# Placement of transfers, and of each group's first context products, in a two-layer attention and expert kernel

### What does this kernel compute?

```python
x = x + L0_xattn(layernorm(x), ctx, mask, Wq, Wk, Wv, Wo)   # softmax(q k^T / sqrt(128)) v, then Wo; 8 kv heads
x = x + L0_ffn(layernorm(x))                                # ternary inputs and weights, 256 x 256
x = x + L1_xattn(layernorm(x), ctx, Wq, Wk, Wv, Wo, gq, gk) # the same with rmsnorm of q and k; 16 kv heads
x = x + L1_ffn(layernorm(x))                                # 64 experts, top 6 of them, and 2 shared ones
```

### Which lines change?

Transfers and one third of the context products move; the arithmetic stays the same. `keep` stores a quarter of a half's queries, `load_N` loads the context for the products, `spread` stores and reloads the reciprocals of the softmax sums that `take_o` (L942) multiplies with, and `clear` zeroes one piece of `token_rows` where it zeroed eight (a seventh of them) at once.

```diff
@@ queries_phase @@
                 if rms:
+                    pool.wait_ge(st_s, H)
                     for tile in range(BUFS):
                         ahead.load_r(pool, r_in, 0, tile)
...
-                ahead.load_T(sp, ctxT_in[0])
-                if not rms:
-                    ahead.load_mask(sp, mask_in[0])
-                sp.wait_ge(padded, 1)
-                ahead.load_N(sp, ctxN_in[0])
-
                 def keep(s):
...
+                ahead.load_T(sp, ctxT_in[0])
+                if not rms:
+                    ahead.load_mask(sp, mask_in[0])
                 for s in range(NG):
                     keep(s)
+                sp.wait_ge(padded, 1)
+                ahead.load_N(sp, ctxN_in[0])
@@ attention_phase @@
                 spread(NB - 2, 3)
+                spread(NB - 1, 0)
                 if load_shared:
                     sp.wait_ge(ctxT_split, 3 * NB)
                     sp.wait_ge(ctxN_split, 3 * NB)
                     load_shared(sp)
-                for g in range(4):
+                for g in range(1, 4):
                     spread(NB - 1, g)
+                if load_shared:
+                    sp.wait_ge(shared_in, 32 * SHARED)
...
-                    for b in range(NB - 1):
-                        pool.wait_ge(scores_taken, SLOTS_B * b + 1)
-                        following.clear(pool, b, NB - 1)
+                    for i in range(following.pieces):
+                        pool.wait_ge(scores_taken, SLOTS_B + 4 * i)
+                        following.clear(pool, i)
...
-                def rest(b, u):
+                def products(b, u, thirds):
                     for g in range(4):
                         i = u - (GROUP_LAST[g] + PRODUCT)
-                        if 0 <= i < NT:
+                        if i in thirds:
                             for j in range(TB * i, TB * (i + 1)):
                                 context_product(b, g, j)
+
+                def rest(b, u):
+
+                    products(b, u, range(1, NT))
                     if 2 <= u < TILES_B + 2:
                         for c in range(3):
                             turn(b, 3 * (u - 2) + c)
...
                             rest(b - 1, u + TILES_B)
                         rest(b, u)
                         if lag:
+                            products(b - 1, u + TILES_B, (0,))
+                        products(b, u, (0,))
+                        if lag:
                             projections(b - 1, u + TILES_B)
                         projections(b, u)
...
                         rest(NB - 1, u)
+                        products(NB - 1, u, (0,))
                         projections(NB - 1, u)
@@ attention_layer, load_shared @@
                     sp.dma_start(sd[0:FC, h], a["wd"][ROUTED + h]).then_inc(shared_in, 16)
-                sp.wait_ge(shared_in, 32 * SHARED)
```

More of the change, by code:

```diff
@@ L588, in attention_phase @@
 def attention_phase(k, tag, rms, X, xnT, ident, identR, part, ahead, qd, Bw, sc_rows, ctxT_in, ctxN_in, mask_in, r_in,
-                    following, routing, load_shared, spent, rden_d):
+                    following, routing, load_shared, shared_in, spent, rden_d):
     nc = k.nc
@@ L1405, in zeros, with clear @@
         pool.memset(self.zero[:], 0.0).then_inc(self.zeroed, 1)
-    def clear(self, pool, part, parts):
-        if part == 0:
+    def clear(self, pool, i):
+        if i == 0:
             pool.wait_ge(self.zeroed, 1)
-        for i in range(self.pieces * part // parts, self.pieces * (part + 1) // parts):
-            lo, hi = self.WIDTH * i, min(self.WIDTH * (i + 1), self.rows.shape[1])
-            pool.dma_start(self.rows[:, lo:hi], self.zero[:, 0:hi - lo]).then_inc(self.cleared, 16)
+        lo, hi = self.WIDTH * i, min(self.WIDTH * (i + 1), self.rows.shape[1])
+        pool.dma_start(self.rows[:, lo:hi], self.zero[:, 0:hi - lo]).then_inc(self.cleared, 16)
     def wait(self, sp):
@@ L2218, in attention_layer @@
                 first[0].close()
-        routing = load_shared = None
+        routing = load_shared = shared_in = None
         if experts:
@@ L2232, in load_shared @@
                     sp.dma_start(sd[0:FC, h], a["wd"][ROUTED + h]).then_inc(shared_in, 16)
-                sp.wait_ge(shared_in, 32 * SHARED)
         attention_phase(k, t, rms, X, xnT, ident, identR, part, ahead, qd, Bw, sc_rows, a["ctxT"], a["ctxN"], a["mask"],
-                        r_rows, following, routing, load_shared, [s for _, sems in spent for s in sems], rden_d)
+                        r_rows, following, routing, load_shared, shared_in, [s for _, sems in spent for s in sems], rden_d)
         rest.close()
```

### Where does the old version spend its time?

One profiled execution on the slowest core, in us unless ns is written; L12 is line 12 of the kernel. 1 busy time (PEld: TensorE's weight loads), 2 busy tenths in 40 slices (PEclk: granted clock), 3 DMA queues, 4 the chain that ended last, 5 costly groups with the idle time before them and its releaser, 6 DMA issues. The chain is left out here.

```text
span 2063.8 us, 35834 instructions
## 1 busy us (share of the span) xinstructions
PE 1936.5 (94%) x10539; PEld 1642.8 (80%) x10539; DVE 1517.3 (74%) x4525; ACT 1283.5 (62%) x3102; POOL 509.3 (25%) x835
## 2 busy tenths in 40 slices
PE   6699999999999999999898999999999998999992
PEld 6588888888888877888677888888888886777661
DVE  5388878888887698877547888888888865555554
ACT  4377777767766587888447777777777762222220
POOL 0100000000000277776202213223223212233331
PEclk9899999999999999999999999999999999999996
DMA  5716515515510220010408566576566433999994
GB/s 183 299 61 225 190 51 217 202 51 206 209 32 13 90 94 24 24 57 4 139 34 216 159 173 172 156 182 171 157 181 171 130 105 89 264 311 314 306 301 162
DMA packets 142451, 316.08 MB, mean 153 GB/s; under 512 B 22154, under 2 KB 88074, under 8 KB 133450
## 3 DMA queue, kind: packets, MB, share of 16 engines
q1 hardware_dynamic: 107946, 162.73, 26.5%
q0 software_dynamic: 34336, 151.32, 23.3%
HBM read 221.87 MB, written 92.08 MB: 152 GB/s over the span
## 5 line engine op out<-in xcount | busy, mean ns | idle before, releaser
L912 DVE TENSOR_TENSOR l_e_lo<-l_T,l_e_hi 128x512 fp32r<-128x512 f32 (+3 forms) x624 | 368.4, 618 | 192.8 <-ACT l_e_hi L1052 192.7
L1052 ACT ACTIVATE l_e_hi<-l_T 128x512 fp32r<-128x512 f32 (+1 forms) x624 | 317.6, 581 | 308.9 <-PE l_T L750 308.8
L750 PE MATMUL l_T<-ident,l_E 128*128 128x128 f32 (+1 forms) x2496 | 301.4, 270 | 4.1 <-DVE l_e_lo L912 3.8
L1044 ACT ACTIVATE l_E<-l_E,l_negm 128x512 f32<-128x512 f32 (+1 forms) x416 | 298.2, 729 | 10.2 <-DVE l_negm L896 10.1
L750 PEld LDWEIGHTS l_T<-ident,l_E 128*128 128x128 f32 (+1 forms) x2496 | 276.2, 140 | 19.7 <-issue 9.4
L734 PE MATMUL l_S<-l_ctxT_hi,l_q_hi 128*128 128x512 f32 (+3 forms) x624 | 267.9, 429 | 20.4 <-DVE l_mx L890 17.7
L764 PE MATMUL l_O<-l_e_hi,l_ctxN_hi 128*128 128x384 f32 (+1 forms) x704 | 250.5, 356 | 22.9 <-DVE xnT L942 20.1
L766 PE MATMUL l_O<-l_e_hi,l_ctxN_lo 128*128 128x384 f32 (+1 forms) x704 | 242.6, 345 | 0.0
L765 PE MATMUL l_O<-l_e_lo,l_ctxN_hi 128*128 128x384 f32 (+1 forms) x704 | 242.2, 344 | 0.0
L1643 ACT ACTIVATE s_sq<-s_ps 128x512 f32<-128x512 f32 (+1 forms) x364 | 215.7, 599 | 38.8 <-PE s_ps L1551 13.4
L736 PE MATMUL l_S<-l_ctxT_hi,l_q_lo 128*128 128x512 f32 (+3 forms) x624 | 238.0, 381 | 0.0
(11 more groups left out here) (303 smaller groups left out, 3894.7 us busy)
## 6 DMA issues: line engine op xcount, KB each, us to landing
token_rows<-zero POOLq DMA_DIRECT2D x56, 1024.0 KB, 13.4
ex_wgu<-in_wgu SPq DMA_DIRECT2D x101, 352.0 KB, 5.1
ex_wd<-in_wd SPq DMA_DIRECT2D x101, 192.0 KB, 6.8
l_side<-r_rows POOLq DMA_DIRECT2D x32, 564.1 KB, 4.6
ex_rows<-token_rows SPq DMA_DIRECT2D x101, 128.5 KB, 7.0
l_ctxT_raw<-in_ctxT SPq DMA_DIRECT2D x16, 722.0 KB, 4.6
l_ctxN_raw<-in_ctxN SPq DMA_DIRECT2D x16, 704.0 KB
l_rden_b<-rden_rows SPq DMA_DIRECT2D x48, 192.0 KB, 3.3
```

The source lines that it names most:

```text
L750: ins = pe.transpose(T_ps[c][0:w, 128 * j:128 * j + rows], E[0:rows, buffer_of(b, t), lo:lo + w], ident[0:rows, 0:rows])
L912: dve.tensor_tensor(e_lo[:, TB * c:TB * c + n, at:at + rows], T_ps[c][:, 0:128 * n].rearrange("p (j q) -> p j q", j=n)[:, :, 0:rows], e_hi ...
L1044: act.activation(E[0:rows, buffer_of(b, t), lo:lo + w], said, ACT.Exp, bias=negm[0:rows, t:t + 1], accum_out=den[0:rows, kk, c:c + 1]).the ...
L1052: act.activation(e_hi[:, TB * c:TB * (c + 1), at:at + rows], T_ps[c][:, :].rearrange("p (j q) -> p j q", j=TB)[:, :, 0:rows], ACT.Copy).th ...
```

### How fast was the old version?

| | before |
|---|---|
| median of 3 runs | 2064.93 us |
| profiled execution: its time, its span | 2065.57 us, 2063.8 us |
| busy share of TensorE, VectorE, ScalarE, GpSimd | 94%, 74%, 62%, 25% |
| mean granted TensorE clock | 0.983 |
| clears of `token_rows` in all | 56 of 1024 KB |
| issued between 60 and 112 us: clears | 8, 20.2 us to landing (median) |
| issued between 60 and 112 us: loads of `l_q_raw` from `q_rows` | 3 of 192 KB, 24.3 us to landing |
| SyncE issues the mask's load, the first `l_q_raw` load | at 77.95 us, at 78.66 us |
| ScalarE converts the first loaded queries for VectorE (L848) at | just before 101.4 us |
| stretch 75 to 80 us: DMA share, rate | 1.02, 317 GB/s |
| stretch 85 to 90 us: DMA share, rate | 1.03, 426 GB/s |

### Did it help?

Faster: a run takes 2.4% less time than it did.

The changed kernel takes 2017.18 us (median of 4 runs, 2016.19 to 2017.91) against 2065.61 us of the kernel before, measured beside it. The ratio is 0.9763, with a 95% interval of 0.9742 to 0.9785: faster, by 48.4 us.

What follows compares the result with a forecast made beforehand. TensorE, busy 94% of the span, was taken as the bound, with gains only where it stands still: 16 + 2.5 + 15 + 5, some 38 us off 2065, less 1 us for later transfers, gives 2028 us, range 2014 to 2046.

Steps and rivals of the forecast that it cites:

- The products: Both attention stages: context products wait 20.1 us in 39 pieces for VectorE; moved behind the transposes, 14 to 17 us gained.
- part would return as waits of the transposes: Both attention stages: the transposes' low halves are ready at nearly the same moment, so 14 to 17 us of 20.1 counted.
- some 3 us of TensorE: Both attention stages: the transposes take some 3 us, behind which VectorE's taking of the group before is long done.
- The clears: Start of layer 0's attention: starting clears one batch later and spread removes nearly all of TensorE's 16 us wait.
- 2.5 us of lost clock: Layer 0's attention start: granted clock 0.50 during the stall and 2.4 us after, then 0.74; about 2.5 us come back.
- The query stage of layer 1: TensorE waits 6.1 us for a staging buffer whose store stands behind context and r loads; stores first gain about 5 us.
- Later loads: Transfers that now come later cost 1 us; in the strongest contrary case, r and context loads cost 10 us at attention's start.

### Why was the prediction right in its direction and short by a quarter?

The kernel was forecast to fall from about 2065 to 2028 us, within 2014 to 2046 us, and came to 2017.2 us against 2065.6 us. The mechanisms named were the right ones. One was given little more than half its size, one was given 5 us too much, and one small one was not seen; that the time still fell inside the range owes something to luck, as these two errors have opposite signs: with the 5 us as well it would have ended near 2012 us, below the range.

**The main cause.** The 48 us are two halves of about the same size. The first third of each group's context products now stands behind the transposes, so that TensorE no longer waits for VectorE to take the group before out of PSUM: with that move alone the kernel took 2042.4 us against 2068.7 us, 26.3 us less. And transfers that TensorE was waiting for no longer stand behind others: with these moves alone the kernel took 2042.8 us, 25.8 us less. The two differences are taken from runs in which the kernel before took 2068.7 us, the 48.4 us from runs in which it took 2065.6 us; as ratios, 0.9878 and 0.9876 multiply to 0.9756, and the changed kernel has 0.9763 (0.9742 to 0.9785).

**The products: right mechanism, counted at 14 to 17 us, measured at 26 us.** This is the term of the sum that was mis-sized. The list of TensorE's waits in the kernel before has the products waiting 20.1 us in 39 pieces for VectorE to take the group before. The forecast took this idle time as all that the 64 groups lose. Two stretches of TensorE's timeline show what is missing (start, duration, instruction, idle time before it). Before:

```profile
412.56 0.35 PE L735 MATMUL l_S<-l_ctxT_lo,l_q_hi 128*128 128x420 f32 x1
412.76 0.35 PE L736 MATMUL l_S<-l_ctxT_hi,l_q_lo 128*128 128x420 f32 x1
413.54 0.44 PE L764 MATMUL l_O<-l_e_hi,l_ctxN_hi 128*128 128x384 f32 x1 [0.43 <-DVE xnT L942]
```

After:

```profile
374.36 0.35 PE L738 MATMUL l_S<-l_ctxT_lo,l_q_hi 128*128 128x420 f32 x1
374.55 0.35 PE L739 MATMUL l_S<-l_ctxT_hi,l_q_lo 128*128 128x420 f32 x1
374.84 1.50 PE L753 MATMUL l_T<-ident,l_E 128*128 128x128 f32 x12
376.10 0.45 PE L767 MATMUL l_O<-l_e_hi,l_ctxN_hi 128*128 128x448 f32 x1
```

A matmul here lasts 0.35 us but the next one starts 0.19 us after it: they overlap. Before a wait, the last one runs out, and its 0.16 us of tail count as busy. The idle time that the trace names is 0.43 us; from start to start it is 0.78 us where it would be 0.19 us, so 0.59 us are lost. Over layer 0 the interval before a first third was 0.64 us in the mean (0.71 us in the median), and before the second and last thirds 0.19 us. That is 0.45 us for a group and 1.8 us for a batch of four, where each batch became 1.9 to 2.0 us shorter. Over both layers the part above 0.19 us adds up to 30.7 us, 3.3 us of it in one piece in the last batch (below); of that, 1.8 us stay in the last batch with the products alone moved, and 1.6 us return as waits of the transposes, which leaves 27.3 us, near the measured 26.3 us. The waits that the list shows in layer 0 come to only 8.7 us in 23 pieces; it leaves out groups whose wait was hidden in the tail.

The Trainium skill, "TensorE: Matmul & The Clock Gate", section "Wait — 56ns, not 53.3ns?", gives 215.7 ns from start to start for back-to-back matmuls of 512 columns at the higher clock; the trace has 0.23 to 0.24 us from start to start for 128x512 matmuls, a little more than that. Each of these matmuls lasts 0.39 us in the trace, so the pitch is not the duration.

That part would return as waits of the transposes was right, and counted about rightly: their waits for VectorE's low halves grew from 3.8 to 6.8 us, in the kernel with the products alone to 5.4 us. In the timeline of the kernel before VectorE does those low halves before it takes the sums (the low half ends at 412.95 us, the taking begins at 412.87 us and ends at 413.48 us, the last score matmul ends at 413.11 us), so that the transposes could start without the wait that held the products. The forecast gave the transposes some 3 us of TensorE; the 12 of one tile take 1.3 us from their start to the first product (374.84 to 376.10 us). That is still longer than the 0.5 us by which the taking ends later than the low half, so nothing in the sum hung on it.

**The clears: counted at 18.5 us, measured at 16.0 us (13.7 us in the traces).** The forecast was that nearly all of the 16.0 us stall would go, and 2.5 us of lost clock with it. With the clears alone moved, the kernel took 2052.7 us against 2068.7 us. By the traces the first batch is 13.7 us shorter, which is the stall's fall from 16.0 to 2.4 us and nothing more: the 2.5 us for the clock did not come back. VectorE's steps for the first tiles behind the stall (`l_negm`, once for each tile) show it. Before, at a granted clock of 0.50 from 100 to 105 us and 0.74 from 105 to 110 us:

```profile
103.72 0.15 DVE L896 TENSOR_REDUCE l_negm<-l_mx 128x1 f32<-128x3 f32 x1
...
113.85 0.16 DVE L896 TENSOR_REDUCE l_negm<-l_mx 128x1 f32<-128x3 f32 x1
```

With the clears alone moved, at 0.80 from 90 to 95 us, 0.86 to 100 us and 1.00 behind:

```profile
92.62 0.16 DVE L896 TENSOR_REDUCE l_negm<-l_mx 128x1 f32<-128x3 f32 x1
...
102.77 0.16 DVE L896 TENSOR_REDUCE l_negm<-l_mx 128x1 f32<-128x3 f32 x1
```

Two tiles took 10.1 us in both. TensorE did not set the pace there: from 90 to 100 us, with the clears moved, ScalarE was busy all the time and TensorE for 7.4 of 10 us. The forecast also took later start and spreading as one thing: with the clears in bursts of 8 or 9 MB again, but each one batch later, the kernel took 2016.9 us, as fast as the changed one. What cost the stall was one burst just ahead of one load, not bursts.

**The query stage of layer 1: counted at 5 us, measured at 6.9 us.** From the start of the stage to the start of attention the trace has 93.3 us before (994.3 to 1087.6) and 86.4 us after. VectorE's wait of 6.9 us for the store that frees the staging buffer is gone. No run moved these transfers alone. With the products alone moved, the stage took 93.7 us, with the clears alone 93.5 us, and with all transfers moved but not the products 86.3 us, so that it was the transfers.

**The last batch: in the sum only as one piece of the products' wait, 6.0 us.** From the moment at which VectorE adds the seventh batch's result of layer 1 to `x` to the same for the last batch, the trace has 60.4 us before and 54.4 us after. Some of these 6.0 us are the products' steady gain, 1.7 us for a whole batch. The rest is a transfer. SyncE used to wait for the shared experts' weights before it stored and reloaded the reciprocals of the last batch. Its issues at the first group of that batch, before:

```profile
1651.47 0.43 SPq L2232 DMA_DIRECT2D l_ctxN_raw<-in_wd  x1
1657.19 1.20 SPq L649 DMA_DIRECT2D rden_rows<-l_rden_T  x4
1663.09 0.34 SPq L652 DMA_DIRECT2D l_rden_b<-rden_rows  x1
```

and after:

```profile
1599.58 1.19 SPq L649 DMA_DIRECT2D rden_rows<-l_rden_T  x4
1604.36 0.34 SPq L652 DMA_DIRECT2D l_rden_b<-rden_rows  x1
1605.13 0.36 SPq L2241 DMA_DIRECT2D l_ctxT_raw<-in_wgu  x1
```

The reload of the first group (`l_rden_b`) was issued 4.0 us behind that addition for the seventh batch before, and 8.9 us ahead of it after. Late as it was, it was the longest piece, 3.1 us, of the 20.1 us that the products waited, where the forecast had counted it without seeing it as a transfer. And the clock fell behind it. The stretches of the kernel before:

```profile
1665.00:1670.00 5.00, 1.88 (x7) 1.65 (x6) 2.64 (x7) 2.75 (x7) 0.00 (x0) 0.75 0.43 117
1670.00:1675.00 5.00, 5.00 (x22) 4.85 (x22) 1.12 (x5) 1.30 (x3) 1.09 (x2) 0.57 0.64 188
```

By an estimate from these rows, 5 us of work at a clock of 0.57 are about 2 us lost, on top of the 3.1 us of the wait. Either part of the change takes about half or more of the 6.0 us away by itself (2.9 us with the products alone, 3.8 us with the transfers alone): either shortens the wait, to 1.8 and 0.7 us, and the clock then stays at 1.00 in both. No run moved this reload alone.

**Later loads: counted at 1 us lost, not seen.** The r rows and the context of layer 1, now loaded later, cost nothing that shows: the stretch from the start of layer 1's attention to the addition of its first batch's result took 107.7 us before, 106.5 us in the changed kernel, and 105.9 us both with the products alone and in the changed kernel with its clears in bursts, which has the later loads too. The expert stage came out 1 to 5 us longer in all five other traces than in that of the kernel before. None of the kernels changes it; 1 to 3 us of that are TensorE's waits for rows loaded from `token_rows` (2.5 us before, 3.4 to 5.9 us in the others), and why these differ is open.

### What carries over to other kernels?

Cost a short, repeated wait of TensorE from start to start, against the same pair of instructions where nothing waits; the idle time in the list of waits leaves out the tail of the last matmul, here 0.16 us of 0.59 us, and over 64 groups the forecast of this part was 15 us instead of 26 us. Count a lower clock as lost time only where TensorE sets the pace: behind the stall in layer 0 it did not, and the 2.5 us counted for it did not exist. In an engine that works in order, put work whose inputs have long been ready between the work that releases a buffer elsewhere and the work that needs it. Bulk transfers that nobody waits for were harmless here, whole bursts at 400 GB/s included, where they were issued 3 us behind the small loads that were wanted next: look at each burst for what goes out just after it.

### What did the runs show of the hardware?

A 3.1 us wait of TensorE, in which it was busy for 1.88 of 5 us, was followed by 5 us of full work at a granted clock of 0.57; waits of 1.8 us and of 0.7 us at the same place, in the kernels with one part of the change, left it at 1.00. At the start of layer 0, from 85 to 95 us, TensorE was busy for 2.71 and 4.12 us of 5 each in the changed kernel and the clock stayed at 1.00; with the clears alone moved it was busy for 3.06 and 3.26 us, and the clock of the stretches from 90 to 100 us was 0.80 and 0.86. So a wait of two to three microseconds can be followed by a lower clock, and a wait of the same length need not: the waits at the start of layer 0 were 2.2 us in the changed kernel and 2.4 us with the clears alone. The lower clock cost time behind the 3.1 us wait, where TensorE was busy all of the next 5 us, and none in layer 0, where ScalarE was.

Nine writes of 1 MB from SBUF kept the DMA at 390 to 418 GB/s for about 20 us beside a TensorE without idle time. But loads of 192 KB, the first of them issued 2 us behind eight such writes, took 24.3 us to land (median of three), where they took 8.5 us without those writes; 2.9 MB of other loads stood ahead of them in both.
